# A dequantising attention-and-MLP kernel: two of GpSimd's steps on every weight unit become VectorE's

**Profiler page.** One profiled execution on the slowest core, in us unless ns is written; L12 is line 12 of the kernel. 1 busy time (PEld: TensorE's weight loads), 2 busy tenths in 40 slices (PEclk: granted clock), 3 DMA queues, 4 the chain that ended last, 5 costly groups with the idle time before them and its releaser, 6 DMA issues.

```text
span 251.8 us, 2863 instructions; the slowest of 8 cores (248.8 to 251.8 us)
## 1 busy us (share of the span) xinstructions
PE 200.3 (80%) x876; PEld 138.5 (55%) x876; DVE 233.8 (93%) x262; ACT 147.6 (59%) x201; POOL 134.1 (53%) x88
## 2 busy tenths in 40 slices
PE   7399988487877979869599998979497879629690
PEld 6289944244466757734597765655364556315440
DVE  8956899899999999999999999999999999999635
ACT  2078798621675988786557776565466767642000
POOL 8905157505259826525826656666565565666001
PEclk9979999755589999988978888888868888875776
DMA  5999838563334542333343554554554444410002
GB/s 123 284 228 285 218 89 239 143 161 95 79 81 100 109 92 71 106 75 91 92 124 68 93 129 92 117 125 125 125 122 110 99 93 128 87 56 0 0 0 83
DMA packets 11407, 28.57 MB, mean 113 GB/s; under 512 B 1792, under 2 KB 2944, under 8 KB 11008
## 3 DMA queue, kind: packets, MB, share of 16 engines
q1 hardware_dynamic: 11168, 28.32, 45.6%
q10 hardware_dynamic: 224, 0.07, 0.1%
HBM read 27.82 MB, written 0.56 MB: 113 GB/s over the span
## 4 chain that ended last, share of the span: by engine, by line
DVE 60%; issue 18%; DMA 8%; PE 4%; SPq 4%; POOL 3%; ACTq 1%; ACT 1%; DVEq 1%; POOLq 0%
DVE sum L204 31%; DVE piece L190 17%; DMA codes<-q_codes 8%; DVE inverses L574 3%; DVE red L641 2%; PE ps_o L829 2%; DVE hid L667 2%; POOL sum L216 1%; PE ps_s L683 1%; SPq L127 1%; ACTq L519 1%; DVE stack_k L608 1%; DVE maxima L648 1%; DVE at_t L578 1%; ACT piece L176 1%
## 5 line engine op out<-in xcount | busy, mean ns | idle before, releaser
L216 POOL TENSOR_TENSOR sum<-sum,piece 128x768 f32<-128x768 f32 x27 | 59.3, 2198 | 97.3 <-DVE sum L204 97.3
L176 ACT ACTIVATE piece<-codes,fold_at 128x768 f32<-128x768 int32 x56 | 52.0, 929 | 54.3 <-POOL sum L216 47.1
L204 DVE SCALAR_TENSOR_TENSOR sum<-piece,sum 128x768 f32<-128x768 f32 x56 | 76.2, 1361 | 0.7
L176 ACT ACTIVATE piece<-piece,fold_at 128x768 f32<-128x768 f32 x56 | 49.9, 924 | 0.4 <-ACT max_rows L506 0.4
L190 DVE TENSOR_SCALAR piece<-codes 128x768 f32<-128x768 int32 x28 | 49.6, 1770 | 0.0
L204 DVE SCALAR_TENSOR_TENSOR sum<-codes,sum 128x768 f32<-128x768 int32 x28 | 34.7, 1241 | 3.0 <-ACT sum L168 3.0
L683 PE MATMUL ps_s<-xt,w_first 128*128 128x256 f32 x96 | 28.4, 459 | 9.3 <-POOL w_first L222 7.1
L683 PE MATMUL ps_s<-xt,w_rest 128*128 128x256 f32 x128 | 35.5, 441 | 0.0
L683 PEld LDWEIGHTS ps_s<-xt,w_rest 128*128 128x128 f32 x128 | 28.9, 226 | 9.9 <-issue 5.3
L222 POOL TENSOR_TENSOR w_rest<-sum,scales 128x768 f32<-128x768 f32 x16 | 32.8, 2048 | 1.1
L683 PEld LDWEIGHTS ps_s<-xt,w_first 128*128 128x128 f32 x96 | 21.6, 230 | 16.9 <-POOL w_first L222 5.4
(11 more groups left out here) (81 smaller groups left out, 246.9 us busy)
## 6 DMA issues: line engine op xcount, KB each, us to landing
codes<-q_codes SPq DMA_DIRECT2D x28, 384.0 KB, 4.6
scales<-absmax SPq DMA_DIRECT2D x56, 192.0 KB, 4.0
wk<-w_t SPq DMA_DIRECT2D x1, 1024.0 KB, 14.2
wv<-w_t SPq DMA_DIRECT2D x1, 1024.0 KB, 18.2
wo<-w_t SPq DMA_DIRECT2D x1, 1024.0 KB, 8.3
wq<-w_t SPq DMA_DIRECT2D x1, 768.0 KB, 8.7
x_in<-x_t SPq DMA_DIRECT2D x2, 256.0 KB, 4.2
y<-x_tok SPq DMA_DIRECT2D x1, 512.0 KB, 6.0
```

The costliest lines, as they stand in the source:

```text
L176: self.nc.scalar.activation(self.piece[:, u % BUFFERS, i - 1], source, ACT.Abs, bias=self.fold_at[:, n:n + 1], scale=self.magnitude(i) if ...
L204: self.nc.vector.scalar_tensor_tensor(total, piece, value, total, op, ALU.add).then_inc(self.joined["dve"], 1)
L216: operations.tensor_tensor(total, total, self.piece[:, u % BUFFERS, i - 1], ALU.add).then_inc(self.joined["pool"], 1)
```

**Timings so far.**

| what | value |
|---|---|
| time, median of 3 runs | 253.33 us (252.88 to 254.26) |
| span of the profiled execution, slowest core | 251.8 us (cores 248.8 to 251.8) |
| VectorE (DVE) busy | 233.8 us, 93% |
| TensorE (PE) busy | 200.3 us, 80% |
| ScalarE (ACT) busy | 147.6 us, 59% |
| GpSimd (POOL) busy | 134.1 us, 53% |
| mean DMA rate | 113 GB/s |

**Reference program.**

```python
x = layernorm(x + attention(x))      # x: (8, 256, 512), 32 heads of 16, causal, f32
x = layernorm(x + ffn(x))

def dequant_nf4(q, absmax, shape):   # q: int32 codes 0..15, one absmax for 64 weights
    w = NF4_CODE[q.reshape(-1)]
    w = w.reshape(-1, 64) * absmax[:, None]
    return w.reshape(shape)

# ffn: M = 1792 hidden features, D = 512
g = x @ Wg.T
u = x @ Wu.T
h = silu(g) * u
return h @ Wd.T
```

**Change tried.** GpSimd's two steps, the last join and the product with absmax, are done by VectorE in all 28 units. The list of who finishes a unit is widened, and `FILLS` is laid out anew. By the new lists VectorE has 7 steps in a unit (196 in all): it has done 15 when the scores begin, 16 when their maxima are taken, 48 when the MLP begins, and 148 in the MLP. The order of the loads is the same.

```diff
--- before.py
+++ after.py
@@ -67,7 +67,7 @@
 POOL_STEPS = [("join", 2), ("scale",)]
 STEPS = {"act": ACT_STEPS, "dve": DVE_STEPS, "pool": POOL_STEPS}
 
-FINISHED_BY_DVE = (UNITS - 1,)
+FINISHED_BY_DVE = tuple(range(UNITS))
 JOINS = {engine: [step[1] for step in STEPS[engine] if step[0] == "join"] for engine in ("dve", "pool")}
 STAGES = {engine: [step[1:] for step in STEPS[engine] if step[0] == "stage"] for engine in ("act", "dve")}
 
@@ -251,11 +251,11 @@
 
 FILLS = {
     'sp': [1, 4, 0, 10, 6, 0, 63, 0],
-    'pool': [13, 10, 1, 30, 0],
-    'act': [0, 1, 2, 0, 2, 0, 2, 0, 2, 1, 2, 0, 2, 0, 4, 1, 11, 1, 4, 0, 3, 1, 1, 1, 0, 2, 0, 1, 1, 1, 2, 0, 1, 1, 1,
-         2, 0, 0, 2, 2, 12, 1, 0, 2, 6, 6, 6, 6, 6, 6, 6, 6, 6, 6, 6, 2],
-    'dve': [0, 0, 2, 0, 3, 0, 1, 0, 2, 0, 3, 0, 2, 0, 4, 0, 0, 3, 0, 0, 0, 0, 1, 0, 1, 1, 1, 0, 1, 0, 1, 0, 1, 1, 3,
-         1, 11, 5, 5, 3, 4, 0, 7, 4, 7, 6, 6, 5, 7, 6, 6, 6, 5, 7, 6, 4, 0, 0],
+    'pool': [0, 0, 0, 0, 0],
+    'act': [0, 0, 1, 0, 2, 0, 1, 0, 2, 0, 2, 0, 1, 0, 4, 1, 6, 0, 0, 0, 0, 0, 0, 0, 1, 2, 0, 0, 1, 2, 1, 0, 0, 2, 1,
+         1, 0, 1, 1, 2, 10, 0, 0, 3, 6, 6, 5, 5, 5, 9, 10, 10, 10, 10, 10, 6, 0],
+    'dve': [0, 0, 0, 0, 2, 0, 1, 0, 2, 0, 2, 0, 1, 0, 5, 0, 0, 2, 0, 0, 0, 0, 0, 0, 0, 0, 0, 0, 0, 0, 0, 0, 0, 0, 1,
+         0, 12, 6, 6, 4, 4, 0, 13, 3, 7, 7, 7, 7, 9, 14, 14, 14, 14, 14, 14, 11, 0, 0, 0],
 }
 
 
```

**Predicted.** VectorE was taken to bound the kernel up to a tail of about 14 us. Some 7 us less work, with 3 us back after the shorter first norm, put the end 4 us earlier: 249.3 us, range 243 to 256 us.

**Outcome.** Slower: a run takes 1.7% more time than it did.

The changed kernel took 258.14 us in the median, the kernel before 253.62 us on the same chip. The ratio is 1.017, with a 95% interval of 1.014 to 1.020. Some executions are disturbed, with the cores of one die at a lower clock (264.99 us here, 249.99 and 256.11 us in the last experiment), and differences are read from the others (258.06 to 258.18 us here).

A forecast was written before the change was run, and what follows sets the result against it.

The forecast's parts named there:

- 7 us less work: VectorE over 28 units: cheaper clamps and joins outweigh the added join and product, some 7 us less work.
- 3 us of it back as idle time: VectorE idling among the score maxima and in late MLP tiles, after the shorter first norm: 3 us back in all.
- VectorE sets the end, and what is taken off it is contention: VectorE bounds the kernel up to a tail of about 14 us; what is removed is waiting that looks like work.
- 5.94 us a unit before and 5.7 after: VectorE's weight unit: five steps less record overlaps, 5.94 us; alone with two joins, two clamps, three dependent steps, 5.7 us.
- Five steps of 6.32 us in all, less five overlaps of 0.08: VectorE's unit before the change: five steps sum to 6.32 us, 5.94 us once record overlaps of 0.08 each are removed.
- the 1.77 and 1.36 us that were used: VectorE before the change: mean times of the clamp that reads codes, 1.77 us, and of the joins, 1.36 us.
- 3 to 4 us among the score maxima: Attention's score maxima: TensorE gives a score every 1.16 us, VectorE needs 0.87, so 3 to 4 us of idle.
- a slow up product that delays the product with silu: MLP from the eighth tile on: TensorE's lowered clock slows an up product and delays the product with silu; no separate size.
- The strongest argument for a slowdown: Attention doesn't shrink, TensorE and loads bound the projections; idle grows 12 us, time 258 us; chance of slower 0.26.

The follow-up runs named there:

- the last experiment: Changed kernel plus 40 small bf16 products on TensorE between gate products and up products in the last eight tiles; 247.2 us, ratio 0.976 against the kernel before.

**Why the prediction was wrong.**

The forecast was 249.3 us, 4 us faster than before; measured were 258.1 us, slower by 1.7% (1.4 to 2.0). The main cause of the slowdown is the new layout of the lists, above all the place of the product with silu. With the late products moved three steps back and nothing else changed, the kernel took 247.6 us, about 10 us less. With the move of GpSimd's steps alone, in the old lists, it took 239.8 us, 18 us less. The place costs so much because the product needs TensorE's up products, which ran at the lower clock behind an idle gap (3.78 us at a granted clock of 0.50): with 40 small products in that gap they took 2.34 us at 0.81, and the kernel 247.2 us.

The forecast was a sum: 7 us less work, 3 us of it back as idle time. Measured up to the tail, VectorE's busy time fell by 14.1 us and its idle time grew by 18.7 us. Both terms were far too small, and it was luck that their errors partly cancelled; the one that turned the sign is the idle time.

- **Right: VectorE sets the end, and what is taken off it is contention.** Its busy time fell by 14.1 us with 54 more instructions, and the tail kept its 14.4 us. The step costs came out in the changed kernel, where GpSimd is idle: clamp 551 ns, join 974 ns, last join 989 ns, product with absmax 957 ns. The Trainium skill, GPSIMD Engine Reference, section "Key points", says that GpSimd shares its SBUF interfaces with VectorE and contends with VectorE instructions in a two-port mode or with two SBUF inputs. The trace agrees: the clamp that reads codes and the join became shorter (from 1770 and 1361 ns), while the reduction that reads one tile in PSUM took 953 ns in both kernels.
- **Mis-sized: the gain of the move, 7 us.** It was worked out over 28 units from means over the whole run, 5.94 us a unit before and 5.7 after. (Five steps of 6.32 us in all, less five overlaps of 0.08, make 5.92; that hardly matters.) In the MLP, where GpSimd was busy 59% of the time, the clamp that reads codes took 2.04 us and the join 1.45 us in the mean, more than the 1.77 and 1.36 us that were used. Sixteen units with thirteen products with silu took 110.9 us there before and 96.1 us with the move alone: 14.8 us, where 0.24 us a unit make 4. In attention the time hardly changed. The price of a unit after, 5.7 us, was right. What was off is a mean over stages with different contention.
- **The step that failed: "I take 3 us back in all".** The idle time of VectorE before the last weight product grew by 18.7 us: 6.4 us in attention and its norm, 12.3 us in the MLP, of which 9.5 us are waits for up products. The prediction looked for 3 to 4 us among the score maxima; before the reductions that take these the wait grew by 1.4 us only, and more came before the low halves of q and k (4.2 us) and the reciprocals (2.4 us), both for ScalarE. The mechanism in the MLP was named, a slow up product that delays the product with silu, but no number was worked out for it. The trace of the kernel before allowed it. Its last tile shows eight up products of 3.41 us and a wait of 3.50 us:

```profile
237.43 3.41 PE L683 MATMUL ps_s<-xt,w_first 128*128 128x256 f32 x8 [2.17 <-DVE w_first L222]
240.88 0.42 DVE L667 TENSOR_TENSOR hid<-ps_s,silu_g 128x256 f32<-128x256 f32 x1 [3.50 <-PE ps_s L683]
```

Three steps of other work, which the new lists put ahead of the product in each late tile, cover 2.3 us of that, and the 1.2 us left in each of seven tiles make 8 us; measured were 9.5. With that term and the rest as it was, the forecast would have been about 257 us.

- **The strongest argument for a slowdown had the right time, 258 us, by luck.** Its reason was that attention would not shrink with VectorE's lighter load, so that idle time would grow by 12 us. Attention did shrink, by 20 us (126.5 to 106.5), and gave up 6.4 us to idling. The larger part of the growth, 12.3 us, came in the MLP.
- **What was never asked** is whether the new layout is better than the old one once the move is made. The forecast priced move and layout together. One is a gain of 13 us and the other a loss of 18 us, of which about 10 are the place of the product with silu and 8 were not tested apart; the sum of two such terms decides nothing about either.

**What to carry to other kernels.**

When a change moves work and lays out the order anew, price and try the two apart: here the move alone gave 5.5% and the new order took more than that back (7.6%). In an in-order list, put a product that needs another engine's answer behind as much independent work as that answer takes at the lower clock, where the other engine has stood idle before it; here three short steps were 10 us over seven tiles. Price contention from the rows of the stage in which the work runs, not from a mean over the run.

**What the runs showed of the hardware.**

GpSimd's elementwise work cost VectorE more than its own execution on VectorE does. Beside it a VectorE clamp took 2.17 us and alone 0.55 us, and sixteen units became 14.8 us cheaper with 30 more of GpSimd's steps on VectorE. A join slowed down as well, 2.44 us here in the kernel before against 0.95 us alone:

```profile
230.75 2.00 POOL L222 TENSOR_TENSOR w_first<-sum,scales 128x768 f32<-128x768 f32 x1
...
231.13 2.44 DVE L204 SCALAR_TENSOR_TENSOR sum<-piece,sum 128x768 f32<-128x768 f32 x1
```

After some 3.3 us without work TensorE ran eight up products at a granted clock of 0.50 and took 3.78 us for them; with 40 small products in the gap it took 2.34 us at 0.81. The gap did not lower the clock each time. With the product with silu three steps later, one group began after 3.67 us without work and ran at 1.00:

```profile
207.94 1.99 PE L683 MATMUL ps_s<-xt,w_first 128*128 128x256 f32 x8 [3.67 <-DVE w_first L222]
```

A VectorE step that reads what the step before it wrote started 1.05 us after it (0.95 us join, then the last join), as here in the changed kernel; one that didn't started after 0.87 us:

```profile
159.07 0.95 DVE L204 SCALAR_TENSOR_TENSOR sum<-piece,sum 128x768 f32<-128x768 f32 x1
...
160.12 0.96 DVE L216 TENSOR_TENSOR sum<-sum,piece 128x768 f32<-128x768 f32 x1
...
161.12 0.96 DVE L222 TENSOR_TENSOR w_rest<-sum,scales 128x768 f32<-128x768 f32 x1
...
161.99 0.95 DVE L204 SCALAR_TENSOR_TENSOR sum<-codes,sum 128x768 f32<-128x768 int32 x1
```

The Trainium skill, VectorE: DVE Perf Modes, section "Rules for kernel authors", advises to lower the number of chained instructions rather than of semaphores; here a dependent start cost 0.1 to 0.2 us, and a unit has three of them, so the order of the steps counts as well.
